# Interleaving the cross-attention stage and the token routing of a decoder layer with other TensorE work

## The edit

The work is the same; its order changes on every engine, and some buffers move.

- Cross stage: the out projections of chunks 2 and 3 behind n1 come first. Units of chunks 0 and 1 are issued between query projections, units of chunks 2 and 3 between the scores and values of chunks 0 and 1. The context keys and values are copied to another region (`xk_c`, `xv_c`) by one DMA.
- The second out projection, the transposes and the logits of chunks 1 to 3 stand between the shared steps of chunk 0, in other PSUM banks.
- Choice of experts, counting, slots and gates stand between the shared steps of chunk 1.
- A shared chunk's output takes two PSUM banks instead of four and is taken by two VectorE copies instead of four. The last two chunks are unrolled.
- GpSimd, not VectorE, adds the shared output of chunks 0 to 2 to the rows: chunks 0 and 1 behind the scatter, chunk 2 behind the gather. The two expert terms of the last chunk are both added after its last step.

Unchanged: two shared chunks ahead of the routed tiles and two behind them, and the loops of the routed tiles, scatter and gather.

Cut to its core (TensorE, then VectorE, then ScalarE and GpSimd):

```diff
-            pe.wait_ge(n1.added, AHEAD * TPC)
             turn(n1, 0)
-            project_queries(0)
+            for g in range(NG):
+                project_queries(0, g)
+            out_projection(n1, 2, wo_s, ss.o_stored[0], S_OUT * (NN + 1))
+            out_projection(n1, 3, wo_s, ss.o_stored[1], S_OUT * (NN + 1))
+            pe.wait_ge(n1.added, NT)
             turn(n1, 1)
...
+            for n in range(CPB):
+                turn(n1, CPB + n)
...
+                for g in range(NG):
+                    project_queries(CPB + n, g)
+                    for v in range(2):
+                        cross_unit(n, g, v, 2 + 2 * v, 2)
...
+            pe.wait_ge(kv_in, 16)
+            for n in range(CPB):
+                pe.wait_ge(cs.top_rows_in[n], 16 * GH)
+                for g in range(NG):
+                    cross_scores(n, g)
+                    cross_unit(CPB + n, g, 0, 0, 1)
+                    if n or g:
+                        cross_values(*divmod(NG * n + g - 1, NG))
+                    cross_unit(CPB + n, g, 1, 0, 1)
...
-            for n in range(2, NCH):
-                out_projection(n2, n, wxo_s, oxT_in[n], X_OUT)
-                turn(n2, n)
-                route(n)
-            pe.wait_ge(n2.added, NT)
...
+            shared_step(0, 0)
+            shared_step(0, 1)
+            pe.wait_ge(logits_taken, 1)
+            out_projection(n2, 2, wxo_s, oxT_in[2], X_OUT, 4)
+            shared_step(0, 2)
+            pe.wait_ge(n2.added, 3 * TPC)
+            turn(n2, 1, 4)
+            route(1)
+            shared_step(0, 3)
+            pe.wait_ge(logits_taken, 2)
+            out_projection(n2, 3, wxo_s, oxT_in[3], X_OUT, 4)
+            shared_step(0, 4)
+            shared_step(0, 5)
+            pe.wait_ge(n2.added, NT)
+            turn(n2, 2, 4)
+            route(2)
+            shared_step(0, 6)
+            pe.wait_ge(logits_taken, 3)
+            turn(n2, 3, 4)
+            route(3)
+            for h in range(7, FH // P + 1):
+                shared_step(0, h)
+            for n in range(1, COVER):
+                for h in range(FH // P + 1):
+                    if n == 1 and h == 4:
                         count_tokens()
+                    shared_step(n, h)
...
+            for h in range(FH // P):
+                shared_hidden(1, h)
+                if h < TOPK:
+                    choose(h)
+                elif h == 2:
+                    count_choices()
+                elif h == 3:
+                    place_experts()
+                elif h == 4:
+                    place_tokens()
+                elif h == 5:
+                    name_experts()
+                elif h == 6:
+                    take_gates()
...
+            add_experts(n, 0, first_added)
+            v.wait_ge(first_added, TPC * NCH)
+            add_experts(n, 1, second_added)
...
+            for n in range(COVER):
+                pool.wait_ge(acc_taken, 2 * (n + 1))
+                chunk = rows[:, TPC * n:TPC * (n + 1), :]
+                pool.tensor_tensor(chunk, chunk, shared[:, TPC * n:TPC * (n + 1), :], ALU.add).then_inc(final_step, 1)
```

More of the change, by code:

```diff
@@ L649, in _ @@
             pool.wait_ge(pads_zero, 2)
-            add_bias(0)
-            add_bias(1)
-            add_bias(2)
+            for n in range(NCH):
+                add_bias(n)
             scale_cross(0)
-            add_bias(3)
             scale_cross(1)
@@ L673, in _ @@
                                             ).then_inc(gathered_in[t // TPC], 16)
+            for n in range(COVER, NCH - 1):
+                pool.wait_ge(acc_taken, 2 * (n + 1))
+                chunk = rows[:, TPC * n:TPC * (n + 1), :]
+                pool.tensor_tensor(chunk, chunk, shared[:, TPC * n:TPC * (n + 1), :], ALU.add).then_inc(final_step, 1)
         @block.scalar
@@ L762, in take_cross_tops, with cross_exponentials, take_logits, shared_silu @@
                 act.activation(xtop_T[0:GH * NG * TPC, n, :], PS[0:GH * NG * TPC, 7, 0:P], ACT.Copy).then_inc(cs.tops_taken, 1)
[L764 to L773, removed]
+            def cross_exponentials(n, g):
+                e = NG * n + g
+                if e >= 2:
+                    act.wait_ge(cs.values_done, e - 1)
+                for hp in range(2):
+                    act.wait_ge(cs.scores_ready, 2 * e + hp + 1)
+                    act.activation(xprobs[0:SKV, e % 2, 2 * hp:2 * hp + 2, :], PS[0:SKV, 2 + 2 * hp:4 + 2 * hp, :],
+                                   ACT.Exp, scale=SCALE).then_inc(cs.exp_done, 1)
+            def take_logits(n):
+                act.wait_ge(logits_ready, n + 1)
+                act.activation(scores[:, TPC * n:TPC * (n + 1), :], PS[:, 4, 0:TPC * NE].rearrange("p (t e) -> p t e", e=NE),
+                               ACT.Copy).then_inc(logits_taken, 1)
+            def shared_silu(n, h):
+                act.wait_ge(hid_ready, 2 * (FH // P) * n + 2 * h + 1)
+                act.wait_ge(hid_done, (FH // P) * n + max(0, h - 1))
+                act.activation(sil[:, h % 2, :], PS[:, 2 * (h % 2), :], ACT.Silu).then_inc(sil_done, 1)
             self_attention(SELF, ss)
-            norm(n1, 0)
-            norm(n1, 1)
             take_turned(n1, 0)
             take_queries(0)
+            act.wait_ge(ss.values_done, SELF.slots + SELF.ns * NN)
+            act.dma_start(kv_copy, kv).then_inc(kv_in, 16)
+            norm(n1, 2)
             take_turned(n1, 1)
+            norm(n1, 3)
             take_queries(1)
@@ L800, in _ @@
             norm(n2, 0)
[L801 to L810, removed]
-                for h in range(FH // P):
[L812 to L817, removed]
@@ L819, in _ @@
-            for n in range(NCH // 2):
-                shared_chunk(n)
+            for g in range(NG):
+                cross_exponentials(3, g)
+            norm(n2, 1)
+            take_turned(n2, 0, 4)
+            take_logits(0)
+            shared_silu(0, 0)
+            shared_silu(0, 1)
+            shared_silu(0, 2)
+            take_turned(n2, 1, 4)
+            take_logits(1)
+            norm(n2, 2)
+            shared_silu(0, 3)
+            shared_silu(0, 4)
+            norm(n2, 3)
@@ L822, in slot_turn @@
+            shared_silu(0, 5)
+            take_turned(n2, 2, 4)
+            take_logits(2)
+            shared_silu(0, 6)
+            take_turned(n2, 3, 4)
+            take_logits(3)
+            act.wait_ge(logits_taken, NCH)
+            act.activation(scores, scores, ACT.Sigmoid).then_inc(scores_done, 1)
+            shared_silu(0, 7)
+            for n in range(1, COVER):
+                for h in range(FH // P):
+                    shared_silu(n, h)
             def slot_turn(j, p):
@@ L841, in _ @@
             slot_silu(TILES - 1, 0)
-            for n in range(NCH // 2, NCH):
-                shared_chunk(n)
+            for n in range(COVER, NCH):
+                for h in range(FH // P):
+                    shared_silu(n, h)
+                    chunk, part = FINISH.get((n, h), (0, 0))
+                    if part == TOPK:
+                        norm(n3, chunk)
             norm(n3, NCH - 1)
@@ L1046, in _ @@
             self_attention(SELF, ss)
[L1049 to L1074, removed]
+            def project_queries(n, g):
+                if NG * n + g >= 2:
+                    pe.wait_ge(cs.queries_taken, NG * n + g - 1)
+                for k in range(KD):
+                    mm = pe.matmul(PS[:, 6 + g % 2, :], wq_s[:, k, g * P:(g + 1) * P], feat_b[:, k, n * CH:(n + 1) * CH],
+                                   start=(k == 0), stop=(k == KD - 1))
+                mm.then_inc(cs.projected, 1)
@@ new lines, in cross_unit @@
+            def cross_unit(n, g, v, bank, buffers):
+                unit = 2 * (NG * n + g) + v
+                pe.wait_ge(cs.queries_taken, NG * n + g + 1)
+                if unit >= buffers:
+                    pe.wait_ge(cs.unit_taken, unit - buffers + 1)
+                for u in range(2):
+                    i = 2 * v + u
+                    for hp in range(2):
+                        out_ = PS[:, bank + hp, 0:4 * SKV].rearrange("p (h u w) -> p h u w", h=2, u=2)[:, :, u, :]
+                        mm = pe.matmul(out_, xq[64 * hp:64 * hp + 64, n, g, i * P:(i + 1) * P], k2[64 * hp:64 * hp + 64, g, n // CPB, :, :],
+                                       start=True, stop=True)
+                mm.then_inc(cs.unit_ready, 1)
@@ new lines, in _ @@
+            pe.wait_ge(kv_in, 16)
+            for n in range(CPB):
+                pe.wait_ge(cs.top_rows_in[n], 16 * GH)
+                for g in range(NG):
+                    cross_scores(n, g)
[3 more added lines that the diff above has]
+                    cross_unit(CPB + n, g, 1, 0, 1)
+                    if n and g == 1:
+                        pe.wait_ge(cs.tops_taken, 2)
+                        turn_cross_tops(2)
@@ L1224, in _ @@
-            pe.wait_ge(shared_w_in, 48)
-            for n in range(NCH // 2):
-                shared_chunk(n)
```

(213 more changed lines are left out.)

284 lines of the change are left out of this document (118 added, 166 removed).

## The computation

```python
x = _layernorm(x + _L0_attn_ref(x, ...))            # causal self-attention, 16 heads of 16, gated queries
x = _layernorm(x + _L0_xattn_ref(x, ctx, ctx, ...)) # cross-attention, 77 context tokens
x = _layernorm(x + _L0_ffn_ref(x, ...))             # feed-forward layer with a shared part and routed experts

# cross-attention
qm, km, vm = (_split_heads(t) for t in (q @ Wq.T + bq, k @ Wk.T + bk, v @ Wv.T + bv))
attn = softmax(qm @ km^T / 4);  out = (attn @ vm) @ Wo.T + bo

# feed-forward layer
shared_out = (_silu(x @ sw1) * (x @ sw2)) @ sw3                # hidden width 1024
scores = _sigmoid(x @ router_w)                                # 16 experts
_, top_idx = top_k(scores + expert_bias, 2)                    # two experts for each token
routed_out = sum over the two of gate * expert_swiglu(x)       # hidden width 256
return shared_out + routed_out
```

## Where the time went without the edit

| | before |
|---|---|
| time, median (lowest to highest) | 898.98 us (898.07 to 900.15) |
| the profiled execution: its own time, its span | 899.18 us, 897.4 us |
| granted TensorE clock, mean | 0.928 |
| TensorE (PE) busy | 784.0 us, 87% |
| VectorE (DVE) busy | 464.9 us, 52% |
| ScalarE (ACT) busy | 304.7 us, 34% |
| GpSimd (POOL) busy | 173.2 us, 19% |
| TensorE's share of the chain that ended last | 70% (VectorE 15%, ACT 3%) |

### One profiled run, no edit

The page is one execution under the profiler, slowest core; times in us unless marked ns, Lnnn a source line. Parts: engine busy times, 40 slices in busy tenths (PEclk is TensorE's granted clock), DMA queues, the critical chain, the costliest instruction groups (busy, mean ns, idle before and its releaser), DMA issues.

```text
span 897.4 us, 12771 instructions
## 1 busy us (share of the span) xinstructions
PE 784.0 (87%) x3844; PEld 409.3 (46%) x3877; DVE 464.9 (52%) x972; ACT 304.7 (34%) x469; POOL 173.2 (19%) x201
## 2 busy tenths in 40 slices
PE   5967699999999996978788676799999999989996
PEld 2633233333333332452524435455656666655553
DVE  2647698888889934151525334531123334331556
ACT  1522245665566565205053230211112222211221
POOL 4424022213112222110100010175000000007600
PEclk8989699999999998988889778799999999999998
DMA  8465805533542022110000129722012222213301
GB/s 275 146 141 144 162 7 114 114 76 57 112 97 59 13 46 47 55 41 7 19 8 19 24 64 349 230 101 88 0 41 89 82 88 87 88 64 100 111 24 47
DMA packets 79295, 77.17 MB, mean 86 GB/s; under 512 B 33470, under 2 KB 71179, under 8 KB 77707
## 3 DMA queue, kind: packets, MB, share of 16 engines
q1 hardware_dynamic: 70716, 61.80, 26.3%
q0 software_dynamic: 3072, 8.39, 3.0%
q10 hardware_dynamic: 5464, 6.45, 2.5%
HBM read 47.05 MB, written 25.03 MB: 80 GB/s over the span
## 4 chain that ended last, share of the span: by engine, by line
PE 70%; DVE 15%; issue 6%; ACT 3%; DMA 3%; POOL 1%; SPq 1%; DVEq 0%; another core or an unknown queue 0%; ACTq 0%; POOLq 0%
PE PS L1209 12%; PE PS L1251 9%; DVE tops L1383 7%; PE PS L940 6%; PE PS L1219 6%; PE PS L927 5%; PE PS L1270 5%; PE PS L881 4%; PE PS L1055 4%; PE PS L899 4%; PE PS L1088 3%; PE PS L1098 2%; PE PS L1072 2%; PE PS L1025 2%; PE PS L1116 2%
## 5 line engine op out<-in xcount | busy, mean ns | idle before, releaser
L1383 DVE TENSOR_REDUCE tops<-PS 128x1 f32<-128x512 f32 (+3 forms) x304 | 180.8, 650 | 27.6 <-PE PS L885 14.2
L733 ACT ACTIVATE region_r<-PS 128x1024 f32<-128x1024 f32 (+2 forms) x192 | 145.2, 809 | 104.3 <-PE PS L927 103.9
L881 PE MATMUL PS<-region_r 96*128 96x128 bf16 (+3 forms) x576 | 111.5, 284 | 14.1 <-DVE tops L1383 12.8
L1209 PE MATMUL PS<-feat_b,region_s 128*128 128x512 f32 (+1 forms) x256 | 118.2, 608 | 0.8 <-DVE region_m L1725 0.8
L927 PE MATMUL PS<-region_r 128*128 128x512 bf16 (+3 forms) x374 | 87.3, 329 | 6.9 <-DMA region_r<-region_r 4.5
L881 PEld LDWEIGHTS PS<-region_r 96*128 96x128 bf16 x576 | 44.3, 99 | 98.6 <-DVE tops L1383 79.8
L1251 PE MATMUL PS<-region_r,region_m 128*128 x188 | 88.7, 594 | 0.5 <-ACT region_m L824 0.4
L940 PE MATMUL PS<-region_r 128*32 128x512 f32 (+3 forms) x768 | 81.9, 500 | 7.4 <-DVE region_s L1450 6.3
L609 POOL TENSOR_SCALAR_AFFINE_SELECT region_r<-region_r 128x512 f32<-128x512 f32 x64 | 40.8, 637 | 180.9 <-ACT region_r L733 180.9
L1209 PEld LDWEIGHTS PS<-feat_b,region_s 128*128 128x128 f32 x256 | 50.0, 196 | 52.1 <-issue 50.5
L1673 DVE TENSOR_TENSOR region_w<-region_m,PS 128x512 f32<-128x512 f32 x32 | 21.9, 687 | 99.8 <-PE PS L1209 99.8
(11 more groups left out here) (142 smaller groups left out, 926.9 us busy)
## 6 DMA issues: line engine op xcount, KB each, us to landing
region_r<-in_rw_dram SPq DMA_DIRECT2D x12, 1024.0 KB, 12.0
slots_x_d<-ntop SPq DMA_DIRECT2D x8, 768.0 KB, 4.5
region_m<-slots_x_d SPq DMA_DIRECT2D x47, 128.0 KB, 2.0
slots_y_d<-region_m SPq DMA_DIRECT2D x47, 128.0 KB, 1.7
q_parts_d<-region_m SPq DMA_DIRECT2D x8, 384.0 KB, 2.6
k_parts_d<-region_m SPq DMA_DIRECT2D x8, 384.0 KB, 2.6
region_r<-q_parts_d SPq DMA_DIRECT2D x8, 384.0 KB, 5.0
region_r<-k_parts_d SPq DMA_DIRECT2D x8, 384.0 KB, 7.4
```

Of the source, the lines that this page charges most:

```text
L733: act.activation(probs[:, st % A.slots, 2 * hp:2 * hp + 2, q0:CH], PS[:, 2 + 2 * hp:4 + 2 * hp, q0:CH], ACT.Exp, scale=SCALE).then_inc(s.e ...
L881: mm = pe.matmul(bank[:, a * w:(a + 1) * w], q_st[0:STACK, p, h0 + a, i * P:(i + 1) * P], k_st[0:STACK, p, h0 + a, k0:k0 + w], start=(a == ...
L1209: mm = pe.matmul(PS[:, 2 * (h % 2) + w, :], ws[:, k, h * P:(h + 1) * P], feat_b[:, k, bass.ds(n * CH, CH)], start=(k == 0), stop=(k == KD ...
L1383: v.tensor_reduce(tops[:, h0:h0 + nh, i, kc], PS[:, banks[k % len(banks)], 0:nh * w].rearrange("p (a w) -> p a w", a=nh), AX.X, ALU.max).t ...
```

## Expected

TensorE was taken to bound the stretch from self-attention to the logits only in part, the rest being waits for short VectorE and ScalarE links; -51 + 29 + 2 = -20 us gave 879 us, shaded to 881 us, range 864 to 901.

## On the chip

New time over old: 0.9661, so faster.

| | before | after |
|---|---|---|
| time, median of 4 (lowest to highest) | 899.57 us (898.07 to 900.26) | 868.33 us (867.62 to 871.05) |
| ratio to before, 95% interval | 1 | 0.9661 [0.9635, 0.9686] |
| profiled execution: span | 897.4 us | 866.0 us |
| granted TensorE clock, mean | 0.928 | 0.951 |

What follows compares the result with a forecast made beforehand.

Steps and rivals of the forecast that it cites:

- Gain ahead of shared chunk 1: Cross stage and shared chunk 0: independent matmuls fill TensorE's waits, so chunk 1 begins near 566 us, a gain of 51 us.
- The late scatter: Shared chunk 1: slots made only there, so the scatter is no longer hidden and TensorE waits some 28 us; +29 us.
- The tail: End of the kernel: one more round of expert sums, 1.6 us, entered in the sum as +2 us.
- The way to end slower: Cross stage: interleaved chains still wait for each other, 20 us gained against 31 us given back, 910 us; slower 0.11.

## Afterwards

### Why the prediction was right in direction and range, and too small in size

The main cause of the measured outcome: the reordered cross stage keeps TensorE busy, so that the same matmuls run at the higher clock with fewer waits; TensorE reaches shared chunk 1, the second of four, 63.4 us earlier. Of that, 28.3 us are lost at once, because the routed tiles wait for a scatter that starts no earlier than before. The forecast added -51, +29 and +2 us; measured were -63.4, +28.3 and +1.6 us, and +2.1 us in the routed tiles, together -31.4 us.

**Gain ahead of shared chunk 1: forecast 51 us, measured 63.4 us. This is the step that was mis-sized.** The mechanism was right; the term that was too large is the work. The forecast put in the work of the stretch at full clock (136 us for the cross stage, 41 us for a shared chunk, 1 us for counting: 178 us) and left 33 us for remaining waits, activation tables and a lowered clock. Afterwards TensorE was idle for 24.9 of 200.4 us and busy for 114.99 + 60.49 = 175.5 us, at a granted clock of 0.98 and 0.95. An estimate of the work at full clock is busy time times granted clock, summed over windows of 2 us: 168.9 us. So about 6.6 us of the busy time went to the lowered clock, and waits and clock together took 31.5 us, close to the 33 us left for them. The forecast did not split the 33 us, so the agreement tests neither part. The work was 9.1 us less than the 178 us. The 136 us had been made from the mean clock of one long window, which counts idle time as well; for the same window of the kernel before, the sum over windows of 2 us is 130.0 us. Of the other 3.1 us about 1 us is the counting, which had moved into chunk 1; the rest is not accounted for.

So of the 13.1 us between the forecast start of chunk 1 (566.5 us by the sum's terms) and the measured one (553.4 us), 9.1 us are work that was put in too high, 1.5 us are waits and clock, and 2.5 us are an earlier begin. The first norm of two chunks had moved into the last steps of self-attention, a part of the diff that its cut leaves out; the first transpose behind that norm, before and after, in the chain of waits:

```profile
355.54 2.21 PE PS L1006 x8
...
352.96 0.60 PE PS L1049 x4
```

The 63.4 us split into 2.5 us of earlier start, 24.9 us less waiting (49.8 to 24.9 us) and 36.0 us of shorter busy time (211.5 to 175.5 us). By the same estimate the work fell only from 172.8 to 168.9 us, so about 32 of the 36.0 us are the clock, which stood at 0.83 and 0.91 before. That a fuller TensorE by itself brings this was tested in one stretch: with 19 useless matmuls put into the waits of the old order, the granted clock in the stretch of the last three chunks' logits rose from 0.70 to 1.00, a chunk's logits went from 3.6 to 1.96 us, and the kernel from 897.3 to 885.7 us, a ratio of 0.987 whose interval [0.9823, 0.9917] leaves out 1. The Trainium skill, "TensorE: Matmul & The Clock Gate", Part 1, says that the array's clock is throttled by default to 1.2 GHz and that activity releases it to 2.4 GHz; the run agrees (0.70 against 1.00). For the cross stage proper the split is read from the traces; no run there changed the clock alone.

**The late scatter: forecast 29 us given back, measured 28.3 us.** The forecast let the slots be made only during chunk 1, so that TensorE would wait for a scatter no longer hidden. The step held in its parts. The scatter was expected 28 us into chunk 1 and came after 26.5 us; the tiles were expected after 72 us and started after 71.2 us; TensorE's wait was expected at 28 us and was 29.0 us. With choice, counting and slots moved in one piece to the front of chunk 1, the scatter and the first tile both came 9.1 us earlier, and the kernel took 859.2 us, 0.9575 of before against 0.9661.

**The tail: forecast +1.6 us, measured +1.6 us.** Two rounds of four expert sums, not one, stand between the last shared step and the last norm.

**Not forecast: +2.1 us in the routed tiles.** After 29 us without a matmul the granted clock was 0.56 in the first 7.5 us of tiles, close to the lower of its two levels (1.2 of 2.4 GHz is 0.5), and the first hidden product took 3.78 us instead of 1.98 us. The first tile to shared chunk 2 took 148.1 us, against 146.0 us before. The extra does not grow with the wait here: with the slots made at the front of chunk 1 the wait was 9.7 us, the clock behind it 0.58, and the same stretch took 148.0 us.

**The way to end slower**, that the interleaved chains would still wait for each other and bring only 20 us, did not come about: no single wait between 353 and 553 us was longer than 2.4 us.

What the sum did not show is where the net gain lies. With the cross stage in its new order, and the second norm's tail and the choice of slots serial as before, the kernel took 865.6 us (0.9641 [0.9603, 0.9679]). Putting that work between shared steps brought shared chunk 1 forward by 26.9 us (580.3 to 553.4 us), and the tiles started 1.6 us later than without it (624.6 against 622.9 us). Half of the change moved work off the path ahead of chunk 1 and delayed, by the same stroke, the one chain that the tiles wait for.

### What to carry to other kernels

When a serial step is spread out among other work, follow what it feeds: here the first tile can start 44.7 us after the first scatter (579.9 to 624.6 us), and before it started 79.7 us after it (580.1 to 659.8 us); those 35.0 us of slack, not TensorE's waits, bounded what could be gained without an earlier scatter, and the first tile came 35.2 us earlier. Spread the work that feeds nothing urgent and leave the chain that starts a long transfer early and in one piece. Where an engine's clock falls with its idleness (here 0.83 before, 0.98 and 0.95 after), price a stretch by its busy time at full clock, since filled waits shorten the work around them as well; and take the clock over short windows, since the mean over 209.5 us gave 136 us of work where windows of 2 us gave 130 us.

### What the runs showed of the hardware

- Matmuls that nobody reads paid for themselves: 19 of them took 11.6 us off the kernel by medians (897.32 to 885.71 us), because the needed ones on the chain ran at the full clock (the out projection of one chunk in 3.70 instead of 5.23 us).
- The 32 indirect DMAs of the scatter kept nearly the same pace in all five kernels, whether TensorE worked or waited: 39.5 us from the first issue to the last before (580.07 to 619.61 us), 40.1 us after (579.85 to 619.93 us) and with the slots made at the front of chunk 1 (570.72 to 610.86 us), 40.2 us with only the cross stage reordered and with the added matmuls. Most took 0.96 us with 0.30 us between them; in the kernels with 40.1 us and more one took 1.55 to 1.69 us. In the changed kernel and the one with the earlier slots the last one landed 2.4 us after its issue.
- After a wait of 9.7 us TensorE's granted clock in the next 7.5 us was 0.58, and after one of 29.0 us it was 0.56; with no such wait it was 1.00 there, before the change and with only the cross stage reordered.
